# Graph attention with an expert layer: the router of chunks 0 to 13 moved into the attention stage

## The chip, the cores and the metric

One core of a Trainium2 chip runs one program. The metric is the device time of one execution in microseconds; lower is better. The profile is one execution of the same program, taken by the hardware profiler. PE is TensorE, DVE is VectorE, ACT is ScalarE, POOL is GpSimd, and SP is the engine that issues most DMAs.

## What is computed

The reference takes x (8192 x 256) and an adjacency matrix of 8192 x 8192 integers:

```python
x = x + gnn(layernorm(x), W, a, adj)          # 4 heads of 64
x = x + ffn(layernorm(x), gamma, beta, Wr, br, W1, b1, W2, b2)

# gnn, per head:
e = leaky_relu(src[:, None] + dst[None, :], 0.2)
e = where(adj > 0, e, -inf); h = softmax(e) @ (x @ W)

# ffn: 8 experts, the two best per token
logits = xn @ Wr + br
top_vals, top_idx = top_k(logits, 2); w = softmax(top_vals)
y = sum over the 2 chosen e of w_e * (gelu(xn @ W1[e] + b1[e]) @ W2[e] + b2[e])
```

With exp of a leaky relu split in two products (one for a positive sum, one for a negative), attention needs no exp per pair: two matrices of 0 and 1 (pair is joined and sum positive; pair is joined and sum negative) are multiplied with rows of V that carry the factors.

## The kernel before

The tokens are cut into 16 chunks of 512 (`CH`), each of 4 tiles of 128 (`TILES`). Four stages follow each other, each with its own block of engine programs, and all engines meet between two stages.

**project** (from L86) normalises x, projects it, makes the factors and V, and stores the source scores by head in `s_dram`. It also starts the loads that attention needs first: two chunks of source rows (`load_src`, L32), each [128, 4 heads, 512] broadcast to all partitions in one DMA, and three pieces of the adjacency matrix (`load_raw`, L38, a DMA transpose of a byte copy of it, which POOL writes with `cast_rows`).

**attend** (from L524) takes the chunks one by one. Within a chunk there are 16 quads `q` of four column tiles; `Q` counts all 256. Per quad:

- ACT (`steps`) makes 12 step matrices, for heads 0 to 2, of 128 x 512 with a Sigmoid of a very steep scale (L687). Every eighth quad (`by_act`, Q % 8 == 4) it also turns the adjacency piece into `A`, a matrix of 0 and 1 (L698).
- DVE makes the four step matrices of head 3 (`compare`, L730), `B` = step and A (`masks`, L751), `A` in the other quads (L741), and step xor B (`others`, L757).
- PE (`products`) multiplies in eight PSUM banks: banks 0 to 3 (one for each token tile) take B, banks 4 to 7 the others. It is 160 matmuls per quad (L844), half with B. All eight banks hold the sums of a whole chunk.

The program order of each engine is written out by hand. The rings are three buffers of `raw` (`RAWS`), three of `step` (`SETS`: ACT and DVE may not write the steps of quad Q before PE has used quad Q - 3), and two of A and B. At a chunk's end ACT reads the banks after its steps of quad 1 of the next chunk (`sums_out`, L706), and DVE, in quad 0, adds to them (L764); PE's quad 0 waits bank by bank for these sums. DVE then makes the denominators in quad 1 and weighs the sums in quads 2 to 4 (`post`). POOL adds the result to x in DRAM (`add`, L659) and casts the adjacency matrix eight times per chunk. SP issues each raw load when the A of three quads before is made; in quad 15 it waits for the chunk's last steps and loads the source rows of the chunk after the next (L35).

**route** (from L852) has all 16 chunks: it loads x1 rows, normalises them (`measure`, `root`, `normalise`), turns them (L1228), scores them with the router's weights (L1238), turns the scores to tokens (L1247), picks the two best experts in groups of two chunks (`choose`, `pick`), counts places for them with small matmuls (`positions`, `locate`), and scatters the normalised rows into regions of the experts in `slot_scratch` with one indirect DMA per tile (L1021). A row is 258 words: 256 values, the token's number, and one gate. There are two passes of scatters: after the first has landed ACT overwrites the gate with that of the second expert (L1082). At the end the tails of the regions are blanked and a table of tiles is stored (L1200 on).

**experts** (from L1285) takes 39 tiles of 512 slots: loads the rows and the weights of their expert, two layers of matmuls (L1543, L1557), a bias (L1500), weighing by the gate in the row (`weigh`, L1437), and an indirect DMA that adds to the output (L1400).

## Time and profile before

| | us |
|---|---|
| median of 3 runs | 2936.68 |
| lowest and highest | 2933.69, 2940.88 |
| the profiled execution | 2941.23 |
| its span, first to last instruction | 2939.5 |

| engine | busy us | share |
|---|---|---|
| PE | 2630.0 | 89% |
| DVE | 2504.3 | 85% |
| ACT | 2423.1 | 82% |
| POOL | 560.3 | 19% |

The page's second part cuts the span in 40 equal slices and gives busy tenths of each. Attention is the long stretch of nines, route the four or five slices with twos to sixes behind it, and the experts the rest:

```profile
PE   7869999999999999999999999999965509999997
ACT  6499999999999999999999999999943305566554
POOL 0000000000000000000000000000003663656565
```

### The profile page before, as it was taken

The page shows a single profiled execution, that of the slowest core. Times are in us where ns is not written, and L with a number is a line of the kernel's source. Part 1 is how long each engine was busy: PE and PEld are TensorE (multiplying, and loading weights), DVE is VectorE, ACT ScalarE, POOL GpSimd, SP SyncE. Part 2 cuts the span into 40 slices and gives each one's busy share as a digit, 9 for nine tenths or more (in the row PEclk, how much of TensorE's full clock was granted, in tenths as well). Part 3 has the DMA queues.
Part 4 walks back from the last instruction along what each step waited for, and adds up shares of the span by engine and source line. Part 5 has one row for each costly group of instructions (what it writes and reads, how often), then busy time and mean ns, then how long its engine had stood idle before and what let it go on. Part 6 is the DMA issues. An engine that isn't in the chain of part 4 may idle for free. (4 is left out here: it accounts for less than half of the span.)

```text
span 2939.5 us, 101694 instructions
## 1 busy us (share of the span) xinstructions
PE 2630.0 (89%) x44926; PEld 2473.2 (84%) x44926; DVE 2504.3 (85%) x3205; ACT 2423.1 (82%) x3931; POOL 560.3 (19%) x458
## 2 busy tenths in 40 slices
PE   7869999999999999999999999999965509999997
PEld 3669999999999999999999999999952208888886
DVE  6989989999999999989999999999964417777775
ACT  6499999999999999999999999999943305566554
POOL 0000000000000000000000000000003663656565
PEclk9989999999999999999999999999986659999999
DMA  6858667675766667666575666662222347877863
GB/s 148 108 102 159 90 92 89 82 85 76 96 78 80 82 83 95 72 82 81 80 96 67 89 81 83 80 87 37 46 62 91 111 153 179 179 177 176 182 163 86
DMA packets 416092, 300.13 MB, mean 102 GB/s; under 512 B 306428, under 2 KB 376452, under 8 KB 407108
## 3 DMA queue, kind: packets, MB, share of 16 engines
q0 software_dynamic: 43200, 109.24, 31.6%
q1 hardware_dynamic: 372452, 184.39, 29.8%
q8 instruction: 354, 5.80, 0.8%
q14 instruction: 86, 0.70, 0.1%
HBM read 385.01 MB, written 129.30 MB: 175 GB/s over the span
## 5 line engine op out<-in xcount | busy, mean ns | idle before, releaser
L687 ACT ACTIVATE g_step<-src,dsharp 128x512 fp8e4<-128x512 f32 x3072 | 1895.2, 713 | 11.9 <-PE g_acc L844 10.4
L844 PE MATMUL g_acc<-V,g_B 128*128 128x130 f16 (+1 forms) x20480 | 1009.1, 210 | 65.9 <-DVE g_B L751 39.6
L844 PEld LDWEIGHTS g_acc<-V,g_B 128*128 128x128 fp8e4 x20480 | 973.4, 97 | 76.7 <-issue 76.3
L844 PE MATMUL g_acc<-V,g_step 128*128 128x130 f16 (+1 forms) x20480 | 1003.3, 209 | 20.7 <-issue 20.3
L844 PEld LDWEIGHTS g_acc<-V,g_step 128*128 128x128 fp8e4 x20480 | 969.8, 97 | 23.4 <-issue 23.1
L751 DVE TENSOR_TENSOR g_B<-g_step,g_A 128x2048 uint32<-128x2048 uint32 x256 | 584.3, 2283 | 17.0 <-ACT g_A L698 7.3
L757 DVE TENSOR_TENSOR g_step<-g_B,g_A 128x2048 uint32<-128x2048 uint32 x256 | 584.3, 2282 | 1.1
L730 DVE TENSOR_SCALAR g_step<-src,ndst 128x512 fp8e4<-128x512 f32 x1024 | 427.0, 478 | 30.5 <-PE g_acc L844 28.9
L59 POOL DMA_DIRECT2D adj_scratch<-in_adj x128 | 116.7, 913 | 1740.7 <-DVE g_B L751 1671.5
L1400 POOL DMA_INDIRECT out<-e_y,e_rows x156 | 294.3, 1886 | 218.6 <-ACT e_y L1437 162.9
L741 DVE TENSOR_SCALAR g_A<-raw 128x2048 fp8e4<-128x2048 fp8e5 x224 | 272.6, 1217 | 0.0
L1452 ACT ACTIVATE e_hid<-e_psH,e_b1c 128x512 f32<-128x512 f32 x156 | 106.4, 682 | 97.6 <-PE e_psH L1543 97.2
L1557 PE MATMUL e_psY<-e_w2h,e_hidh 128*128 128x256 f32 x624 | 175.0, 280 | 0.0
L1557 PE MATMUL e_psY<-e_w2h,e_hidl 128*128 128x256 f32 x624 | 174.9, 280 | 0.0
L1557 PE MATMUL e_psY<-e_w2l,e_hidh 128*128 128x256 f32 x624 | 174.3, 279 | 0.0
L1021 POOL DMA_INDIRECT slot_scratch<-r_rows,r_slot x128 | 124.3, 971 | 98.8 <-ACT r_rows L1078 61.7
L1543 PE MATMUL e_psH<-e_xTh,e_w1h 128*128 128x512 f32 x312 | 130.3, 418 | 10.4 <-issue 6.1
L1437 ACT ACTIVATE e_y<-e_y,e_rows 128x256 f32<-128x256 f32 x156 | 66.7, 499 | 77.1 <-DVE e_y L1500 77.1
L1543 PE MATMUL e_psH<-e_xTh,e_w1l 128*128 128x512 f32 x312 | 124.1, 398 | 0.0
L1543 PE MATMUL e_psH<-e_xTl,e_w1h 128*128 128x512 f32 x312 | 123.9, 397 | 0.0
L1557 PEld LDWEIGHTS e_psY<-e_w2h,e_hidh 128*128 128x128 f32 x624 | 117.1, 188 | 7.1
L1557 PEld LDWEIGHTS e_psY<-e_w2l,e_hidh 128*128 128x128 f32 x624 | 117.0, 188 | 7.1
(173 smaller groups left out, 1857.3 us busy)
## 6 DMA issues: line engine op xcount, KB each, us to landing
adj_scratch<-in_adj POOLq DMA_DIRECT2D x128, 512.0 KB, 8.8
e_rows<-slot_scratch SPq DMA_DIRECT2D x39, 516.0 KB, 4.1
e_w1raw<-in_L_ffn_W SPq DMA_DIRECT2D x39, 512.0 KB, 5.2
e_w2raw<-in_L_ffn_W SPq DMA_DIRECT2D x39, 512.0 KB, 4.4
src<-src_scratch SPq DMA_DIRECT2D x16, 1024.0 KB, 11.3
p_xin<-in_x SPq DMA_DIRECT2D x16, 512.0 KB, 3.4
out<-g_sums POOLq DMA_DIRECT2D x16, 512.0 KB, 11.6
r_xs<-out SPq DMA_DIRECT2D x16, 512.0 KB, 4.2
```

Of the source, the lines that this page charges most:

```text
L59: pool.dma_start(to[c, m // (CASTS // 2), p0:p0 + P // (CASTS // 2)], adj.rearrange("(k p q) j -> k p q j", q=2, p=P // (CASTS // 2))[k]). ...
L687: last = nc.scalar.activation(step[Q % SETS][:, h, jj, :], src[c % 2][:, h, :], ACT.Sigmoid, bias=dsharp[:, QT * q + jj, h:h + 1], scale=S ...
L730: last = nc.vector.tensor_scalar(step[Q % SETS][:, LAST, jj, :], src[c % 2][:, LAST, :], ndst[:, tile:tile + 1], None, ALU.is_gt, saturate ...
L741: nc.vector.tensor_scalar(to, bits, 0.0, None, ALU.is_gt, saturate=False).then_inc(s_Adve, 1)
L751: nc.vector.tensor_tensor(words(B[Q % PAIR]), words(step[Q % SETS]), many(Q), ALU.bitwise_and).then_inc(s_B, 1)
L757: nc.vector.tensor_tensor(words(step[Q % SETS]), words(B[Q % PAIR]), many(Q), ALU.bitwise_xor).then_inc(s_C, 1)
L844: last = nc.tensor.matmul(acc[:, bank, at:at + hi - lo], mask[:, h, jj, t * P:(t + 1) * P], rows[:, lo:hi], start=(q == 0 and jj == 0 and ...
L1021: nc.gpsimd.indirect_dma_start(out=slots, out_offset=bass.IndirectOffsetOnAxis(slot[:, k, t:t + 1], 0), in_=rows[:, t, :], in_offset=None) ...
L1400: nc.gpsimd.indirect_dma_start(out=out, out_offset=bass.IndirectOffsetOnAxis(rows[t % RING][:, j, D:D + 1].bitcast(U32), 0), in_=y[k][:, j ...
L1452: copy(hid[n % RING][:, :], psH[n % AHEAD][:, :], ACT.Gelu, bias=b1c[t % 2][:, m:m + 1]).then_inc(s_gelu, 1)
L1543: last = nc.tensor.matmul(psH[n % AHEAD][:, :], w[k][:, kd, m * P:(m + 1) * P], x[k][:, kd, :], start=(i == 0), stop=(i == len(products) - 1))
L1557: last = nc.tensor.matmul(psY[k][:, j, :], h[r][:, j * P:(j + 1) * P], w[k][:, m, :], start=(m == 0 and i == 0 and j % 2 == 0), stop=(m == ...
```

## The change

The router of chunks 0 to 13 is done inside the attention stage, two chunks behind; chunks 14 and 15 stay in `route`, which now has `NC = 2`.

- **Source rows** are loaded head by head into six places of [128, 512] (`SEATS`, `seat`, `load_head`) instead of two of [128, 4, 512]. Head 3 and head 0 of the next chunk are loaded in quad 4, heads 1 and 2 in quad 15. ACT's steps run head by head, and wait for the row of each head.
- **Raw pieces** have two buffers instead of three. ACT makes A once per chunk (Q % 16 == 8) instead of twice.
- **In quads 11 to 15** of chunk c the x1 rows of chunk c - 1 are loaded (q 11), DVE measures them (q 12), POOL takes the root with 14 small operations (`root`, three Newton steps) and DVE normalises them (q 15).
- **In quads 0 to 5** of the chunk after, PE turns the rows behind the products of banks 0 to 3 (into banks 6 and 7), ACT reads them into two free source places, PE scores them into bank 5, and the order of the banks in quad 0 is 0, 1, 2, 3, 4, 6, 7, 5. Logits (q 1) and places (q 3) come in the unused columns of banks 0 and 1. DVE picks in quad 2. ACT reads the places and writes both gates in quad 5. POOL works out the slots and scatters the eight row tiles in quad 6.
- **One scatter pass:** a row has 260 words, with the first expert's rank and both gates in it. The table has a third row with each tile's expert as a rank, and DVE picks the gate in the experts stage with three small operations per tile (`gates`).
- All constants of the router are made by POOL at the start of attention, before ACT and PE begin.

```diff
-    rows = s_dram.rearrange("(u h) n -> u h n", u=1)[:, :, c * CH:(c + 1) * CH].broadcast_to([P, H, CH])
-    sp.dma_start(ahead["src"][c % 2][:, :, :], rows).then_inc(ahead["src_loaded"][c % 2], 16)
+def seat(c, h, H):
+    return H * c + (0 if h == H - 1 else h + 1)
+def load_head(sp, s_dram, ahead, c, h, H):
+    at = seat(c, h, H)
+    row = s_dram[h:h + 1, c * CH:(c + 1) * CH].broadcast_to([P, CH])
+    sp.dma_start(ahead["src"][at % SEATS][:, :], row).then_inc(ahead["src_loaded"][at % SEATS], 16)
...
-    RAWS, SETS, PAIR = 3, 3, 2
+    RAWS, SETS, PAIR = 2, 3, 2
...
-            return Q % 8 == 4
+            return Q % QUADS == 8
...
# SP, attention
-                if q == QUADS - 1 and c + 2 < NC:
-                    sp.wait_ge(s_step, QUADS * (c + 1))
+                if q == 4 and 1 <= c < NC - 1:
+                    sp.wait_ge(s_step, QUADS * c)
+                    if c >= LATE:
+                        sp.wait_ge(s_rlgps, c - LATE + 1)
+                    load_head(sp, s_dram, ahead, c + 1, LAST, H)
+                    load_head(sp, s_dram, ahead, c + 1, 0, H)
+                if q == 11 and 1 <= c <= ROUTED:
+                    sp.wait_ge(s_out, 16 * c)
+                    if c >= 2:
+                        sp.wait_ge(s_rsc, 16 * 2 * TILES * (c - 1))
+                    for b in range(2):
+                        sp.dma_start(rows[:, 2 * b:2 * b + 2, 0:D], x1_v[c - 1, :, b]).then_inc(s_rx, 16)
+                if q == QUADS - 1 and c + 1 < NC:
                     sp.wait_ge(s_cmp, QUADS * (c + 1))
-                    load_src(sp, s_dram, ahead, c + 2, H)
+                    load_head(sp, s_dram, ahead, c + 1, 1, H)
+                    sp.wait_ge(s_head, c + 1)
+                    load_head(sp, s_dram, ahead, c + 1, 2, H)
...
# POOL, attention
+            def root(r):
+                pool.wait_ge(s_raggr, r + 1)
+                done(ts(v[:, :], meanvar[:, :, 1], 1.0 + LN_EPS, LN_EPS * LN_EPS, ALU.mult, ALU.add))
+                done(ts(rstd[:, :].bitcast(U32), v[:, :].bitcast(U32), -0.5, ROOT_MAGIC, ALU.mult, ALU.add))
+                for n in range(ROOT_STEPS):
+                    done(tt(vyy[:, :], rstd[:, :], rstd[:, :], ALU.mult))
+                    done(tt(vyy[:, :], vyy[:, :], v[:, :], ALU.mult))
+                    done(ts(vyy[:, :], vyy[:, :], -0.5, 1.5, ALU.mult, ALU.add))
+                    last = tt(rstd[:, :], rstd[:, :], vyy[:, :], ALU.mult)
...
+                if r >= 0 and q == 4:
+                    locate(r)
+                if c and q == 6:
+                    add(c - 1)
+                    if r >= 0:
+                        pool.wait_ge(s_rgate, r + 1)
+                        scatter()
+                if 1 <= c <= ROUTED and q == 12:
+                    root(c - 1)
...
# ACT, attention
-            act.wait_ge(s_half, 1)
+            act.wait_ge(s_rconst, 7)
+            act.wait_ge(s_rsmall, 64)
...
+                steps_of(Q, 0)
+                if routing and q == 2:
+                    rows_turned(c)
+                elif routing and q == 3:
+                    logits_read(c)
+                elif routing and q == 5:
+                    places_read(c)
+                steps_of(Q, 1)
+                if routing and q == 2:
+                    scored(c)
+                steps_of(Q, 2)
...
# DVE, attention, at the end of a quad
+                if c >= LATE - 1 and q == 2:
+                    choose(c + 1 - LATE)
+                if 0 <= c < ROUTED and q == 12:
+                    measure(c)
+                if 0 <= c < ROUTED and q == 15:
+                    normalise(c)
...
# PE, attention, ahead of the products of a bank
+                if (q, bank) == (0, 4):
+                    turn_rows(c)
+                elif (q, bank) == (0, TURNED[0]):
+                    score_rows(c)
+                elif (q, bank) == (0, SCORED):
+                    pe.wait_ge(s_rscore, r + 1)
+                elif (q, bank) == (1, LOGITS + 1):
+                    logits_by_token(c)
+                elif (q, bank) == (2, LOGITS):
+                    pe.wait_ge(s_rlg, r + 1)
+                elif (q, bank) == (3, PLACES + 1):
+                    positions(c)
+                elif (q, bank) == (4, PLACES):
+                    pe.wait_ge(s_rplc, r + 1)
...
# route
-    NT, NC, KD = N // P, N // CH, D // P
+    NT, NC, KD = LATE * TILES, LATE, D // P
...
# experts, DVE, ahead of the bias
+                tt(gate[k][:, :], given[:, :, D + 2], given[:, :, D + 3], ALU.subtract).then_inc(s_gate, 1)
+                nc.vector.scalar_tensor_tensor(out=gate[k][:, :], in0=given[:, :, D + 1], scalar=mine[:, t:t + 1],
+                                               in1=gate[k][:, :], op0=ALU.is_equal,
+                                               op1=ALU.mult).then_inc(s_gate, 1)
+                tt(gate[k][:, :], gate[k][:, :], given[:, :, D + 3], ALU.add).then_inc(s_gate, 1)
```

## Rows read from the trace of the kernel before

**Rows 1.** Windows: stretch, its length, busy us of each engine, PE clock, DMA share, GB/s.

```profile
671.20:796.20 125.00, 120.90 (x2560) 119.84 (x2560) 118.99 (x127) 124.68 (x205) 8.86 (x9) 1.00 0.64 83
...
2190.00:2350.00 160.00, 83.93 (x298) 35.82 (x298) 75.18 (x320) 51.68 (x96) 75.00 (x89) 0.66 0.32 105
```

**Rows 2.** Timeline of POOL (start, us, engine, line): route's beginning, last scatter, experts' beginning.

```profile
2183.18 0.20 POOL L65 MEMSET r_ident<- 128x128 f32 x1 [5.93 <-POOLq L543]
...
2415.20 0.96 POOL L1021 DMA_INDIRECT slot_scratch<-r_rows,r_slot  x1 [0.30 <-issue]
2420.82 0.20 POOL L65 MEMSET e_ident<- 128x128 f32 x1 [4.66 <-POOLq L871]
```

**Rows 3.** Waits in 300 to 2160: who for whom, total us, times, longest.

```profile
DVE g_sums L764 <- ACT g_sums L706: 51.3, 14, 4.1
...
DVE g_step L730 <- PE g_acc L844: 25.5, 45, 3.0
```

**Rows 4.** Timeline around one chunk's end (in brackets the idle time before, and its releaser).

```profile
1134.30 36.87 ACT L687 ACTIVATE g_step<-src,dsharp 128x512 fp8e4<-128x512 f32 x60
...
1156.49 0.36 SPq L35 DMA_DIRECT2D src<-src_scratch  x1
...
1171.07 2.25 ACT L706 ACTIVATE g_sums<-g_acc 128x260 f32<-128x260 f32 x8
1171.47 1.17 DVE L764 TENSOR_TENSOR g_sums<-g_sums,g_acc 128x195 f32<-128x195 f32 x4 [3.90 <-ACT g_sums L706]
...
1175.82 1.67 DVE L730 TENSOR_SCALAR g_step<-src,ndst 128x512 fp8e4<-128x512 f32 x4
...
1177.41 2.28 DVE L751 TENSOR_TENSOR g_B<-g_step,g_A 128x2048 uint32<-128x2048 uint32 x1
1179.61 1.22 DVE L741 TENSOR_SCALAR g_A<-raw 128x2048 fp8e4<-128x2048 fp8e5 x1
...
1180.74 2.28 DVE L757 TENSOR_TENSOR g_step<-g_B,g_A 128x2048 uint32<-128x2048 uint32 x1
```

**Rows 5.** Timeline of route: turned rows, scores, picks, measuring, normalising.

```profile
2207.65 1.42 ACT L1055 ACTIVATE r_xT<-r_psX,r_cols 128x512 f32<-128x512 f32 x2
...
2208.01 1.09 PE L1228 MATMUL r_psX<-r_ident,r_rows 128*128 128x128 f32 x8
...
2209.12 1.88 PE L1238 MATMUL r_psS<-r_xT,r_wr 128*8 128x512 f32 x4
...
2211.04 0.68 ACT L1066 ACTIVATE r_score<-r_psS,r_br 8x512 f32<-8x512 f32 x1 [1.98 <-PE r_psS L1238]
...
2211.83 0.22 DVE L1147 TENSOR_REDUCE r_best<-r_logits 128x8 f32<-128x64 f32 x1 [6.70 <-ACT r_logits L1071]
...
2214.88 1.40 DVE L1111 BATCH_NORM_STATS2 r_stats<-r_xs 128x6 f32<-128x256 f32 x4
...
2216.90 1.38 DVE L1125 TENSOR_SCALAR r_rows<-r_xs,r_meanvar,r_rstd 128x256 f32<-128x256 f32 x4
```

**Rows 6.** Groups by line: busy us, mean ns, idle before and its releaser.

```profile
L698 ACT ACTIVATE g_A<-raw,g_half 128x2048 fp8e4<-128x2048 fp8e5 x32 | 63.8, 1994 | 0.0
...
L1500 DVE TENSOR_TENSOR e_y<-e_psY,e_b2b 128x1024 f32<-128x1024 f32 x39 | 47.7, 1224 | 66.7 <-PE e_psY L1557 66.7
```

**Rows 7.** Timeline of POOL at attention's start, and of POOL and DVE in route.

```profile
157.93 0.10 POOL L662 MEMSET g_half<- 128x1 f32 x1 [80.52 <-POOLq L96]
...
2191.65 0.14 POOL L997 IOTA r_rev<- 128x8 f32 x1 [7.64 <-issue]
...
2191.88 1.88 DVE L1125 TENSOR_SCALAR r_rows<-r_xs,r_meanvar,r_rstd 128x256 f32<-128x256 f32 x4
...
2192.32 0.24 POOL L1011 IOTA r_rows<- 128x64 uint32 x1
```

**Rows 8.** DMA issues: KB each, median us from issue to landing.

```profile
src<-src_scratch SPq DMA_DIRECT2D x16, 1024.0 KB, 11.3
...
raw<-adj_scratch SPq DMA_TRANSPOSE x256, 8.0
```

More of the change, by code:

```diff
@@ new lines, in scatter, with locate @@
+            def scatter():
+                for k in range(2):
+                    for t in range(TILES):
+                        nc.gpsimd.indirect_dma_start(out=slots,
+                                                     out_offset=bass.IndirectOffsetOnAxis(slot[:, k, t:t + 1], 0),
+                                                     in_=rows[:, t, :], in_offset=None).then_inc(s_rsc, 16)
+            def locate(r):
+                pool.wait_ge(s_rplc, r + 1)
+                done(tt(place[:, :, :], place[:, :, :], run[:, :].unsqueeze(1).broadcast_to([P, TILES + 1, NE]),
+                        ALU.add))
+                for k, chosen in enumerate((first, second)):
+                    done(tt(tmp[:, :, :], chosen[:, :, :], place[:, 0:TILES, :], ALU.mult))
+                    folded(slot_f[:, :], tmp)
+                    done(nc.gpsimd.tensor_copy(slot[:, k, :], slot_f[:, :]))
+                done(nc.gpsimd.iota(rows[:, :, D].bitcast(U32).rearrange("p (b q) -> p b q", b=2),
+                                    pattern=[[2 * P, 2], [1, 2]], base=CH * r, channel_multiplier=2))
+                nc.gpsimd.tensor_copy(run[:, :], place[:, TILES, :]).then_inc(s_rrun, 1)
+                pool.wait_ge(s_rrun, r + 1)
@@ L673, in _ @@
+            add(NC - 1)
+            pool.wait_ge(s_rsc, 16 * 2 * TILES * ROUTED)
             pool.wait_ge(s_out, 16 * NC)
@@ L676, in _, with steps_of @@
         def _(act):
+            def steps_of(Q, h):
+                c, q = Q // QUADS, Q % QUADS
+                if q == 0:
+                    src_ready(act, c, h)
+                    act.sem_inc(s_carry, 1)
+                for jj in range(QT):
+                    last = nc.scalar.activation(step[Q % SETS][:, h, jj, :], src_of(c, h)[:, :], ACT.Sigmoid,
+                                                bias=dsharp[:, QT * q + jj, h:h + 1], scale=SHARP, saturate=False)
+                if h == LAST - 1:
+                    last.then_inc(s_step, 1)
+                elif h == 0 and q == QUADS - 1 and c + 1 < NC:
+                    last.then_inc(s_head, 1)
@@ L828, in products @@
             def products(c, turn, q):
-                for bank in range(NB):
+                banks = FIRST_QUAD if q == 0 and c >= LATE else range(NB)
+                for bank in banks:
                     term, t = bank // TILES, bank % TILES
                     mask = (B[q % PAIR], step[(turn + q) % SETS])[term]
+                    if c >= LATE:
+                        router(c, q, bank)
                     if bank == 0:
@@ L1194, in _ @@
             normalise(NC - 1)
-            for g in range(NG - 2, NG):
+            for g in range(max(0, NG - 2), NG):
                 choose(g)
@@ L1280, in _, with experts @@
             by_token(NC - 1)
-            for g in range(NG - 2, NG):
+            for g in range(max(0, NG - 2), NG):
                 positions(g)
-def experts(nc, slots, table, NS, gamma, beta, w1, b1, w2, b2, out):
+def experts(nc, carrier, slots, table, NS, gamma, beta, w1, b1, w2, b2, out):
     N, DO = out.shape
```

429 lines of the change are left out of this document (313 added, 116 removed).

## The prediction

> **What bounds the kernel now.** I read the windows of the trace first. One chunk of the attention stage (the stretch 671.20 to 796.20) takes 125.0 us. ScalarE (ACT) is busy 124.68 us of it, TensorE (PE) 120.90 and VectorE (DVE) 118.99, at a granted clock of 1.00 [rows 1]. So ACT sets the chunk, PE is 4 us behind it and DVE 6 us. There are 16 such chunks. The route stage after them is the opposite case: in the stretch 2190 to 2350 no engine is busy for more than 83.93 of 160 us [rows 1]. It begins at 2183.18 and the experts begin at 2420.82, 237.6 us in all [rows 2]. So the question is what 14 routers cost inside a stage with three nearly full engines, against what leaves a stage that is half empty.
>
> The waits of 300 to 2160 say where DVE's 6 us lie: 51.3 us in 14 times before its sums (3.7 a chunk), because ACT's sums come late, and 25.5 us in 45 times before the comparisons, for PE [rows 3]. The timeline at one chunk's end shows the order: ACT's sums at 1171.07, DVE's first four at 1171.47 after 3.90 us idle [rows 4]. ACT writes those sums after two more quads of steps, so it cannot give them earlier than the ring of three step buffers lets it run.
>
> **Route stage.** It keeps two chunks instead of 16. Before, the first pick of two chunks stands at 2211.83 [rows 5], 28.65 us after the stage begins. With all roots ahead of the turning and no third chunk between, I take 25 (estimate; the bound from above is 28.65). The picks of eight tiles run 3.05 us for 13 small operations (2211.83 to 2214.88 [rows 5]), one copy more gives 3.3. The positions and places are 7 more such steps and a few small matmuls: 2.5. Scattering can thus begin at +31. It has 16 indirect DMAs at 0.96 + 0.30 = 1.26 us; 15 spacings are 18.9; from the last issue at 2415.20 to the next stage at 2420.82 are 5.6 [rows 2]. Together 55.5 to 55.7. Blanking the tails and the table run beside the scatter. The gain is 237.6 - 55.7 = **181.9 us**, at worst 178. The half-empty stage also had gates written by a second pass that waited for the first pass's scatters; that goes with it.
>
> **Attention, per routed chunk, engine by engine.**
> ACT loses one of two mask conversions (A), 1.99 us each [rows 6]. It gains two reads of turned rows (1.42 together), the scores (0.68) [rows 5] and four tiny activations, at most as long together as the scores. I charge 0.6 for them. Net +0.7: 124.7 becomes 125.4 busy.
> PE gains eight transposes (1.09), four score matmuls (1.88) [rows 5], and about 0.7 for logits and positions. That is +3.6: 120.9 becomes 124.5.
> DVE gains one A (1179.61 to 1180.74, 1.13 [rows 4]); 14 pick steps, at most 3.3 as above with half the elements, I take 3.1; measuring (2214.88 to 2216.90 less a reciprocal, 1.84); normalising 1.38 [rows 5]. Together +7.4: 119.0 becomes **126.4**. DVE becomes the fullest engine.
>
> Do the holes take it? Of DVE's 6 us idle, the normalising at q 15 and the measuring at q 12 fall ahead of the hole before the sums, and can use its 3.7. The pick falls at q 2, behind the sums, where DVE is already late: comparison 1175.82, masks 1177.41, A 1179.61 [rows 4]. A quad of products is 120.90/16 = 7.5 us of PE. Walking the first quads with T as the end of PE's last product of the old chunk, near ACT's sums at 1171.07: banks 0 to 3 end at T+4.1, the transposes at T+5.2. ACT finished head 0 of its third quad at T+4.0 (its sums, then four steps at 36.87/60 = 0.61 us [rows 4]), so it waits 1.3 us with its heads 1 and 2 queued behind, for which DVE's masks wait in turn, and reads the rows until T+6.75. PE has had bank 4 by T+6.15, waits until T+6.9, and ends its quad near T+11.5, where the products alone would end at T+7.5. Then DVE has 8.3 us and, with the pick, 11.4 us of work in quads of 7.5. PE waits some 0.4 to 0.8 us for masks in three quads. DVE's pick waits for the logits with the next comparison queued behind it, but by the walk they are there 5 us earlier. So all three engines pass the same delays on to each other. I leave 1.5 us of idle time on DVE, and add what GpSimd takes from it.
>
> GpSimd (POOL) gets some 27 small operations per chunk (the root 14, the places 13). The trace has nothing like that beside DVE in attention. Bound from below: nothing, if they never meet. A gain is excluded, since nothing is taken from POOL there. Bound from above: in the route stage DVE's four normalising operations take 1.88 us at 2191.88, against 1.38 at 2216.90, and the first runs beside POOL's iotas and memsets [rows 5, 7]. If each of 27 operations held DVE for the 0.24 us of the longest iota there, that were 6.5 us. I take 0.1 each, a little under the 0.14 of the short iota [rows 7], since the operations are small and not each meets a DVE operation that it can hold: 2.7 us.
>
> Chunk: 126.4 + 1.5 + 2.7 = 130.6, against 125.0: **+5.5 us, 14 times, +77**. Bounds: +1.4 (126.4 with nothing on top) and +11.5 (126.4 with 6.5 and 3.7 on top, 136.6). Chunks 0 and 1 have no router and an A less on ACT: -1.5 each, -3.
>
> The Trainium skill, "SBUF — State Buffer", section "SBUF: two separate sides", says that GpSimd and VectorE arbitrate for a shared port pair by an exclusive lock. The lock matters when VectorE runs a two-port mode, or two SBUF inputs against a GpSimd read; the loser blocks for the whole instruction. The masks read two tiles, so by that rule the time would be nearer rival B's 2894 than 2838. The 1.88 against 1.38 us agrees with it in direction.
>
> **Stage start.** POOL now makes all constants before ACT and PE start, where it made one column at 157.93. In the route stage its first iota stood 7.64 us idle behind its memsets [rows 7]. The same kind of iota stands here for the first time since the all-reduce. With the memsets before it and the selection after it that is **+9 us** (bounds 0 and 10; I take the whole, as ACT and PE both wait for the last constant). Four small loads hide behind it.
>
> **Queues.** SP's queue now has waits for the scatters (s_rsc), for the sums added to x1 (s_out), for the logits (s_rlgps) and for head 0 (s_head) in front of later raw loads. Eight scatters at 1.26 are 10 us from q 6 on; the wait is at q 11, some 30 us later: nothing. The raw ring goes from three to two. A transpose lands 8.0 us after issue [rows 8]; two quads less an A are 14.5 us, so it is hidden, with 6 us of slack. The source row loads move: before, 1024 KB landed in 11.3 us [rows 8], issued at 1156.49 [rows 4], some 14 us before ACT's sums. Now two heads are loaded there, and two at q 4 with a whole chunk of slack. The first of the late pair goes out at about ACT's end of the chunk less 2 us and is needed 2.5 us after that end: 4.5 us for 256 KB, a quarter of 11.3 being 2.8. Nothing, if it is not queued behind a transpose. Its price otherwise is rival C.
>
> **Experts.** Three tiny operations per tile on DVE (some 0.6 us), ahead of the bias, where DVE stood idle 66.7 us in 39 times, 1.7 each [rows 6]. Hidden; without cover 39 x 0.6 = 23 us. I take 0. Rows wider by 8 of 1032 bytes: nothing.
>
> **Sum.** The profiled span is 2939.5. Without the routed chunks' term it becomes 2939.5 + 9 - 3 - 181.9 = 2763.6; with their 77 it is 2840.6. The run around it took 2941.23 and the median is 2936.68, so 2.8 comes off: **2838 us**.
>
> **The rivals.**
> A, the holes take nearly all: chunk +1.4. For it: DVE's sum alone is only 126.4, and 3.7 us of its hole is right where the new work falls. Against: the pick has no hole. 2763.6 + 19.6 - 2.8 = **2780**. Chance 0.17.
> B, POOL holds DVE for its whole operations: +9.5 (the middle of 7.5 and 11.5). For it: 1.88 against 1.38; against: POOL's operations here are shorter than those. 2763.6 + 133 - 2.8 = **2894**. Chance 0.2.
> C, the late source heads land behind the transpose issued just before them: 8.0 + 2.8 from there instead of 2.8, so ACT waits some 5 us at each chunk. ACT then has 125.4 + 1.3 + 5.1 = 131.8, plus a coupling loss of 1: +8, **2873**. Chance 0.13. DMA engines are not full there; two transposes in flight are.
> D, slower than before: raw loads cannot follow with two buffers. The cycle is landing + A 1.13 + some 0.3 of semaphores for two quads. The gain left, 181.9 - 6 = 176, is spent over 256 quads at 0.69 us each, that is quads of 8.5 instead of 7.8, which needs a landing of 15.6 us throughout. The median is 8.0; a chunk moves 83 GB/s x 125 us = 10 MB now [rows 1] and routing adds about 1.5. At 16 us it gives 2936.7 + 256 x 0.2, some **2988**. Chance 0.04.
> E, the start does not pay what I charge: the constants cost nothing and the route stage is 50 long: 2838 - 9 - 5.5 = **2824**, inside the forecast's own range.
>
> **How the numbers follow.** Forecast (with E) 0.46, own range 2808 to 2868 (+3.4 to +7.6 a chunk); A 0.17, B 0.2, C 0.13, D 0.04. The range for 8 in 10 reaches into A at 2785 and past B's middle to 2900. A measurement tells about 0.3% (9 us) from no change. Faster by more: 0.94; within: 0.02; slower: 0.04.
>
> **What would show it.** The attention stage's chunks: DVE busy 126 to 129 of about 130.5. DVE's wait before the sums falls from 3.7 us to under 1.5. POOL's small operations beside DVE's masks: if the spacing of masks to A (2.20 now, 1177.41 to 1179.61 [rows 4]) rises, B. ACT waiting on a source load at q 0: C. DVE waiting on raw: D. The route stage at 55 us. ACT's first step 9 us later. It is wrong most easily in the per-chunk term, which is multiplied by 14.

## The result: slower, and where the time went

The kernel before took 2938.61 us (median of 4 runs), the changed one 3015.64 (3004.99 to 3049.56, 4 runs). The ratio is 1.0287 with an interval of 1.0252 to 1.0323: slower, where the prediction had 2838 us and gave slower a chance of 0.04. The profiled span is 3006.5 us, 67.0 more than the 2939.5 of before. A run that lies more than 1.5% above the fastest of its kernel (e2 and e6 below have one each) is left out of the medians and ratios.

The page of the changed kernel, in its first two parts (busy time of each engine; the span in 40 slices, in tenths):

```profile
PE 2628.8 (87%) x44989; PEld 2501.2 (83%) x44989; DVE 2538.3 (84%) x3382; ACT 2380.8 (79%) x3919; POOL 1358.0 (45%) x842
...
PE   7769899897998989898989797989699936999997
...
POOL 0000036462536452636464645546462613666665
```

Two things changed in the slices. The stretch of nines of attention now has sevens and eights in it, and POOL, idle there before, is busy for half of it: 1358.0 us against 560.3, for 14 routers of small work. The hole of the route stage has shrunk from four slices to two.

The timeline of POOL in the changed kernel gives the borders of the stages (start, length, engine, line; in brackets the idle time before and its releaser):

```profile
2440.56 0.20 POOL L76 MEMSET r_ident<- 128x128 f32 x1 [7.76 <-POOLq L563]
...
2491.60 0.20 POOL L76 MEMSET e_ident<- 128x128 f32 x1 [3.68 <-POOLq L1219]
```

Route starts at 2440.56 instead of 2183.18 and lasts 51.0 us instead of 237.6 [rows 2]. So the route stage gave back 186.6 us (forecast 181.9), the experts another 3.8, and attention became 257.4 us longer, where I had forecast 83 (77 + 9 - 3).

The timeline of ACT shows how it is spread. It reads the sums of chunks 0, 1 and 14 here:

```profile
311.99 2.25 ACT L926 ACTIVATE g_sums<-g_acc 128x260 f32<-128x260 f32 x8
...
440.61 2.25 ACT L926 ACTIVATE g_sums<-g_acc 128x260 f32<-128x260 f32 x8
...
2297.87 2.25 ACT L926 ACTIVATE g_sums<-g_acc 128x260 f32<-128x260 f32 x8
```

The first sums come 16.4 us later than before (at 295.60 there). Chunk 1 takes 128.6 us, and the 13 chunks from there to chunk 14 take (2297.87 - 440.61) / 13 = 142.9 each, against 125.0 [rows 1] and a forecast of 130.6. That is 3.6 + 13 x 17.9 = 236 of the 257. The difference between chunk 1 and the later ones is a first clue: chunk 1 measures and normalises rows like the others, but no scatters of an earlier chunk lie ahead of its loads. (It has no turning of rows and no picks either, so it is no more than a clue.)

The windows view over one such chunk (its length, busy us of PE, PE's loads, DVE, ACT and POOL, PE's clock, DMA share, GB/s):

```profile
1151.10:1294.90 143.80, 127.39 (x2584) 125.09 (x2582) 124.63 (x155) 124.15 (x208) 75.89 (x44) 0.94 0.55 80
```

DVE is busy 124.63 us and ACT 124.15, near the 126.4 and 125.4 that the prediction had counted. But the chunk is 19 us longer than either. No engine is the bound. All stand together for a part of it, and the granted clock is 0.94 where it was 1.00; PE's 127.39 us are above the 124.5 that the prediction had counted.

The waits of 300 to 2160 in the changed kernel (who, for whom, us in total, times, longest) and, of the same kernel, SP's own:

```profile
POOL n_small L776 <- DVE n_tmp L1071: 198.7, 13, 21.7
ACT g_step L848 <- PE g_acc L1191: 177.4, 43, 22.1
DVE n_tmp L1067 <- DMA n_rows<-out: 151.3, 11, 22.2
PE g_acc L1191 <- DVE g_B L972: 138.8, 23, 20.4
...
DVE g_sums L985 <- ACT g_sums L926: 35.8, 13, 4.1
...
ACT g_step L848 <- DMA src<-src_scratch: 27.7, 14, 4.7
```

```profile
SPq L740 <- DMA slot_scratch<-n_rows,n_slot: 125.1, 12, 18.8
```

The first four of these rows have the same longest time of 20 to 22 us. They are one event: DVE waits for the x1 rows that it is to measure (151.3 us in 11 times), PE waits for DVE's masks, ACT for PE, and POOL for DVE. Behind it stands SP, which waits 125.1 us in 12 times for the scatters of the chunk before, ahead of the load of those rows. The wait before DVE's sums, by contrast, fell only from 51.3 to 35.8 us [rows 3]. There is a second, smaller wait for a DMA: ACT for a source row, 27.7 us in 14 times.

One event in full. The timeline of POOL:

```profile
1210.94 6.82 POOL L790 DMA_INDIRECT slot_scratch<-n_rows,n_slot  x1 [0.30 <-issue]
1218.07 6.82 POOL L790 DMA_INDIRECT slot_scratch<-n_rows,n_slot  x1 [0.30 <-issue]
1225.19 6.82 POOL L790 DMA_INDIRECT slot_scratch<-n_rows,n_slot  x1 [0.30 <-issue]
...
1233.81 2.32 POOL L790 DMA_INDIRECT slot_scratch<-n_rows,n_slot  x1 [0.30 <-issue]
1236.44 2.61 POOL L790 DMA_INDIRECT slot_scratch<-n_rows,n_slot  x1 [0.30 <-issue]
1239.05 1.33 POOL L70 DMA_DIRECT2D adj_scratch<-in_adj  x2
1242.59 0.95 POOL L70 DMA_DIRECT2D adj_scratch<-in_adj  x1 [2.21 <-DVE g_B L972]
...
1262.79 5.86 POOL L780 TENSOR_TENSOR n_small<-n_small 128x4 f32<-128x4 f32 x1
```

The timeline of SP in the same stretch:

```profile
1241.43 1.25 SPq L742 DMA_DIRECT2D n_rows<-out  x2
1242.73 32.03 SPq L54 DMA_TRANSPOSE raw<-adj_scratch  x4
```

And that of DVE:

```profile
1216.77 1.66 DVE L951 TENSOR_SCALAR g_step<-src,ndst 128x512 fp8e4<-128x512 f32 x4
1218.36 2.28 DVE L972 TENSOR_TENSOR g_B<-g_step,g_A 128x2048 uint32<-128x2048 uint32 x1
1220.56 1.21 DVE L962 TENSOR_SCALAR g_A<-raw 128x2048 fp8e4<-128x2048 fp8e5 x1
1221.69 2.27 DVE L978 TENSOR_TENSOR g_step<-g_B,g_A 128x2048 uint32<-128x2048 uint32 x1
1223.89 1.66 DVE L951 TENSOR_SCALAR g_step<-src,ndst 128x512 fp8e4<-128x512 f32 x4
...
1259.56 1.41 DVE L1067 BATCH_NORM_STATS2 n_tmp<-n_rows 128x6 f32<-128x256 f32 x4 [13.93 <-DMA n_rows<-out]
```

The eight scatters of quad 6 begin at 1206 and end at 1239, some 33 us, where the prediction gave them 10. SP can issue the row load only at 1241.43. The casts that stood behind the scatters in POOL's queue go out between 1239 and 1244, around it, and DVE has the rows 18 us after their issue. It stands 13.93 us. The windows view over that stand:

```profile
1245.60:1259.60 14.00, 7.62 (x163) 7.44 (x160) 0.07 (x2) 14.00 (x24) 0.00 (x0) 0.85 1.02 136
```

The DMA engines are full in it (share 1.02, against 0.55 over the chunk), and PE's granted clock is 0.85. So the rows are late twice over: issued late, and slow to land. That the casts make the landing slow fits this row, but no run tests it by itself.

The three long scatters end at 1217.76, 1224.89 and 1232.01, each 1.0 us after a block of four comparisons of DVE has begun (1216.77, 1223.89, 1231.02), and each lasts one quad of DVE (7.12 us) less the gap of 0.30. So these three wait through the masks, the making of A and the xor, and get in at the next comparisons. The small operation at 1262.79 does the same: 5.86 us for a product of 128 x 4 values, where others of its size take 0.32. Not every scatter waits for the comparisons: the one at 1233.81 begins within the masks and ends after 2.32 us, while the xor runs.

From the page's fifth part (busy us, mean ns, idle before) in the changed kernel:

```profile
L972 DVE TENSOR_TENSOR g_B<-g_step,g_A 128x2048 uint32<-128x2048 uint32 x256 | 584.5, 2283 | 24.1 <-issue 21.4
...
L790 POOL DMA_INDIRECT slot_scratch<-n_rows,n_slot x112 | 419.7, 3748 | 34.1 <-issue 34.1
...
L780 POOL TENSOR_TENSOR n_small<-n_small 128x4 f32<-128x4 f32 x42 | 189.3, 4506 | 3.3
```

A scatter takes 3.75 us in the mean, against 0.96 in the route stage of before [rows 2]. DVE's masks take 2283 ns, as before (2.28 [rows 4]). So one of the two engines holds the other, but it is DVE that holds POOL, the opposite of the prediction's rival B.

### The profile page after: what moved, and what is told of

Its sections match the earlier page's. It is cut to its first block and busy times, and to the rows that moved or that the text cites. A ratio compares the mean times of both kernels' runs of the same rounds, so it can differ in the third digit from the quotient of the medians.

```text
span 3006.5 us, 102567 instructions
## 1 busy us (share of the span) xinstructions
PE 2628.8 (87%) x44989; PEld 2501.2 (83%) x44989; DVE 2538.3 (84%) x3382; ACT 2380.8 (79%) x3919; POOL 1358.0 (45%) x842
## 5 line engine op out<-in xcount | busy, mean ns | idle before, releaser
L1191 PE MATMUL g_acc<-V,g_B 128*128 128x130 f16 (+1 forms) x20480 | 1045.6, 213 | 236.8 <-DVE g_B L972 173.2
L1191 PEld LDWEIGHTS g_acc<-V,g_B 128*128 128x128 fp8e4 x20480 | 1007.7, 99 | 245.3 <-issue 244.5
L972 DVE TENSOR_TENSOR g_B<-g_step,g_A 128x2048 uint32<-128x2048 uint32 x256 | 584.5, 2283 | 24.1 <-issue 21.4
L978 DVE TENSOR_TENSOR g_step<-g_B,g_A 128x2048 uint32<-128x2048 uint32 x256 | 585.4, 2287 | 0.6
L70 POOL DMA_DIRECT2D adj_scratch<-in_adj x128 | 99.8, 781 | 918.1 <-DVE g_B L972 860.7
L790 POOL DMA_INDIRECT slot_scratch<-n_rows,n_slot x112 | 419.7, 3748 | 34.1 <-issue 34.1
L962 DVE TENSOR_SCALAR g_A<-raw 128x2048 fp8e4<-128x2048 fp8e5 x240 | 292.5, 1219 | 6.6 <-issue 6.6
L780 POOL TENSOR_TENSOR n_small<-n_small 128x4 f32<-128x4 f32 x42 | 189.3, 4506 | 3.3
L1067 DVE BATCH_NORM_STATS2 n_tmp<-n_rows 128x6 f32<-128x256 f32 x56 | 19.7, 414 | 151.3 <-DMA n_rows<-out 151.3
L1771 ACT ACTIVATE e_y<-e_y,e_gate 128x256 f32<-128x256 f32 x156 | 66.8, 499 | 73.0 <-DVE e_y L1850 73.0
```

The lines of the kernel that those rows point to most:

```text
L780: done(tt(vyy[:, :], vyy[:, :], v[:, :], ALU.mult))
L790: nc.gpsimd.indirect_dma_start(out=slots, out_offset=bass.IndirectOffsetOnAxis(slot[:, k, t:t + 1], 0), in_=rows[:, t, :], in_offset=None) ...
L962: nc.vector.tensor_scalar(to, bits, 0.0, None, ALU.is_gt, saturate=False).then_inc(s_Adve, 1)
L972: nc.vector.tensor_tensor(words(B[Q % PAIR]), words(step[Q % SETS]), many(Q), ALU.bitwise_and).then_inc(s_B, 1)
L978: nc.vector.tensor_tensor(words(step[Q % SETS]), words(B[Q % PAIR]), many(Q), ALU.bitwise_xor).then_inc(s_C, 1)
L1191: last = nc.tensor.matmul(acc[:, bank, at:at + hi - lo], mask[:, h, jj, t * P:(t + 1) * P], rows[:, lo:hi], start=(q == 0 and jj == 0 and ...
```

## The experiments

Theory: the scatters are slow because DVE is full, SP's wait for them makes the row load late, and all engines stand; beside it late source heads cost some 5 us a chunk. Rivals: the row load is slow by itself (rival 1); the scatters are slow because of the DMA traffic (rival 2); the new work itself costs more than counted (rival 3; the expectation of e2 calls it rival 2). Ratios below are to the kernel before, with their 95% interval.

**1. No wait for the scatters (e2_staged).** The x1 rows go into the buffer of the sums, which is free at that time, so that SP needs no wait. The scatters stay as they are.

```diff
-                    if c >= 2:
-                        sp.wait_ge(s_rsc, 16 * 2 * TILES * (c - 1))
...
-                        sp.dma_start(rows[:, 2 * b:2 * b + 2, 0:D], x1_v[c - 1, :, b]).then_inc(s_rx, 16)
+                        sp.dma_start(staged[:, 2 * b:2 * b + 2, :], x1_v[c - 1, :, b]).then_inc(s_rx, 16)
...
# ACT, before it reads the next sums into that buffer
+                    if bank == 0 and 1 <= c <= ROUTED:
+                        act.wait_ge(s_rnrm, c)
...
# DVE, before it normalises into rows
+                if r:
+                    dve.wait_ge(s_rsc, 16 * 2 * TILES * r)
```

> The x1 rows go into the buffer of the sums, which is free then, instead of the row buffer that the scatters still read; SP's wait for the scatters at q 11 goes, the load stays at q 11. Theory (SP's queue stands behind the scatters, and DVE behind the load): DVE's wait for the rows falls from 151 us in all to under 50, and the time from 3006 to 2860 to 2900 us. Rival 1 (the load is slow by itself, 17 us to landing, whatever it waits for): DVE's wait stays over 100 us, the time over 2950. Rival 2 (the chunk is long because POOL's small operations and DVE's own new work fill it): no change, 3000.

2886.7 us (2870, 2887 and 2908; a fourth run took 2941), 0.983 [0.976, 0.990]. One wait moved, and the kernel that was 2.9% slower than the one before is 1.7% faster: 129 us less. The scatters are as slow as in the changed kernel, and DVE's wait for rows is gone from the list of waits. The page:

```profile
L790 POOL DMA_INDIRECT slot_scratch<-n_rows,n_slot x112 | 425.4, 3798 | 34.1 <-issue 34.1
```

So most of what was lost is not the slow scatter itself but who waits for it in order.

**2. The same with the load two quads earlier (e3_staged_q9).** `q == 11` becomes `q == 9`.

> As e2, with the load at q 9 instead of q 11. Theory: with two more quads (16 us) no wait for the rows is left, the chunk is 129 to 131 us, the time 2845 to 2865 us. Rival 1 (the load is slow by itself): it lands 16 us earlier as well, so this run is faster than e2 by over 60 us. Rival 2: no change, 3000.

2891.2 us, 0.983 [0.981, 0.985], the same as e2 within the noise, and above the 2845 to 2865 that I had expected. With the wait gone, the rows come early enough at quad 11 too. Rival 1 is out. What is left is no wait for the rows; ACT waits 48.7 us in 14 times for source rows here (300 to 2160).

**3. The scatters in four pairs (e4_spread).** On top of e3, two scatters each behind the casts of quads 6, 8, 10 and 12.

```diff
+            LOTS = {6: 2, 8: 2, 10: 2, 12: 2}
...
-                        scatter()
+                if c and r >= 0 and q in LOTS:
+                    scatter(q)
```

> As e3, with two scatters behind each of the casts of q 6, 8, 10 and 12 instead of eight in q 6. If the casts that pile up behind eight scatters cost time (through DMA engines that are full when row loads or transposes are issued), this is 5 to 20 us faster than e3. If only the wait for the rows mattered, it is within 5 us of e3. If the root at q 12 now comes late behind two scatters, DVE's wait for it at q 15 (8 us in all) grows and the run is slower by up to 50 us.

2870.6 us, 0.977 [0.975, 0.979], 20.6 us faster than e3. The mean scatter in attention fell from 3619 to 2689 ns. Fewer scatters now stand in a row across the masks, and no casts pile up behind them; which of the two gives the 20 us is not shown. From the sums of chunk 1 to those of chunk 14 a chunk takes (2155.13 - 442.00) / 13 = 131.8 us. That is 1.2 over the forecast of 130.6, with ACT still waiting 37.1 us in 17 times for source rows. Rival 3 is out: the new work costs what was counted.

**4. Masks and xor in four pieces (e6_split).** In the changed kernel, DVE's two long operations of quads 7 to 11 are cut by head. If POOL gets in between two instructions of DVE, the scatters become short.

```diff
-                nc.vector.tensor_tensor(words(B[Q % PAIR]), words(step[Q % SETS]), many(Q),
-                                        ALU.bitwise_and).then_inc(s_B, 1)
+                heads = H if 7 <= Q % QUADS <= 11 else 1
+                n = H // heads
+                for h in range(heads):
+                    last = nc.vector.tensor_tensor(words(B[Q % PAIR])[:, h * n:h * n + n], words(step[Q % SETS])[:, h * n:h * n + n],
+                                                   many(Q)[:, h * n:h * n + n], ALU.bitwise_and)
+                last.then_inc(s_B, 1)
...
# the same for the xor
```

> The changed kernel as it is, but DVE's two long operations of the masks (2.28 us each) are split in four by head in quads 7 to 11. If DVE's long operations keep POOL's descriptors waiting, a scatter falls from 3.75 us to under 2.5, SP's wait for the scatters (125 us) and DVE's for the rows (151 us) fall by more than half, and the time by 60 to 120 us, less some 25 us for the extra starts on DVE. If scatters are slow because the DMA engines are busy, they stay at 3.7 us and the run is slower by 10 to 30 us.

3071.6 us (3056 to 3098), 1.046 [1.040, 1.053], and my expectation missed. The profiled execution was a fourth and the longest one (3127 us), so its totals are a direction only. The groups of 300 to 2160:

```profile
L790 POOL DMA_INDIRECT slot_scratch<-n_rows,n_slot x88 | 438.9, 4987 | 26.8 <-issue 26.8
...
L1075 DVE BATCH_NORM_STATS2 n_tmp<-n_rows 128x6 f32<-128x256 f32 x48 | 16.8, 412 | 232.6 <-DMA n_rows<-out 232.6
```

The scatters became longer (4987 ns), and so did DVE's wait for rows. Of the 55 scatters from 430 to 2160 that took over 5 us, 21 ended in the comparisons, 23 a further 0.2 us behind them and 11 while DVE stood idle; none ended further into the pieces. So more borders are not more openings, and the pieces make DVE fuller. I sharpened the theory to this: what lets POOL in is a stretch in which DVE idles or runs its comparisons. Experiment 8 shows that this is not the whole rule.

**5. DVE idles 2 us a quad (e9_short_xor).** In the changed kernel, with its SP wait.

```diff
-                nc.vector.tensor_tensor(words(step[Q % SETS]), words(B[Q % PAIR]), many(Q),
-                                        ALU.bitwise_xor).then_inc(s_C, 1)
+                n = 1 if 7 <= Q % QUADS <= 11 else QT * CH // 4
+                nc.vector.tensor_tensor(words(step[Q % SETS])[:, :, 0:n], words(B[Q % PAIR])[:, :, 0:n],
+                                        many(Q)[:, :, 0:n], ALU.bitwise_xor).then_inc(s_C, 1)
```

> The changed kernel as it is, but in quads 7 to 11 DVE leaves out nearly the whole xor (one word per head is done), so that it stands idle some 2 us in each of these quads; the step matrices there are not what they should be, and the output isn't. If scatters wait for DVE to leave the port (the scatter needs a stretch in which DVE is idle or compares), a scatter falls from 3.75 us to under 2, SP's wait for the scatters (125 us) and DVE's for the rows (151 us) nearly vanish, and the time is 2830 to 2880 us. If the DMA engines hold the scatters, they stay at 3.7 us and the time over 2960.

2865.8 us (2 runs), 0.975 [0.973, 0.978]. The kernel leaves out nearly the whole xor in quads 7 to 11, so its second products there are not those of attention; it is there for its times. PE and ACT have their full work, the DMA traffic is that of the changed kernel, and only DVE has a hole in five quads of 16. The groups of 300 to 2160:

```profile
L780 POOL TENSOR_TENSOR n_small<-n_small 128x4 f32<-128x4 f32 x42 | 212.8, 5066 | 3.3
L790 POOL DMA_INDIRECT slot_scratch<-n_rows,n_slot x104 | 167.4, 1610 | 31.7 <-issue 31.7
...
L1068 DVE BATCH_NORM_STATS2 n_tmp<-n_rows 128x6 f32<-128x256 f32 x56 | 19.6, 412 | 0.0
```

Scatters of 1610 ns, and no wait for rows: they are done before SP comes to its wait. The root's operations in quads 12 to 15, where the xor is whole, are as slow as before. So rival 2 is out, and DVE's occupancy is shown as the cause of the long scatters. The time by itself is no price for them, since DVE also has some 2 us less work in each of 80 quads. The row load itself now lands in 8.8 us instead of 17.3 (the medians of the DMA view).

**6. The room alone (e5_no_routing).** `LATE = 16`: raw ring of two, six source places, one A by ACT, constants at the start, one scatter pass. But all 16 chunks are routed in the route stage.

> The changed kernel with the lag set to 16 chunks: no router in attention, all 16 chunks in the route stage with one pass of scatters, but six places for source rows, two raw buffers, one A by ACT and all constants at the start. It prices the room that was made. Theory (room is nearly free): start +9, chunks 124 to 126 us, attention's end at 2192 to 2200 instead of 2183. Rival (source heads that come late and transposes with two buffers cost what the chunks grew): chunks 129 us or more, attention's end past 2240. The route stage with one pass: 128 scatters of 1.27 us are 163 us, so 200 to 215 us instead of 237.6. Time 2910 to 2930 us by the theory.

3008.0 us, 1.024 [1.022, 1.025]. A kernel in which nothing is moved is almost as slow as the changed one. My theory (2910 to 2930 us) missed, and the rival held (chunks of 129 us or more, attention's end past 2240: it is 2267.10). The chunks take (2130.35 - 312.33) / 14 = 129.9 us. Its route stage, 227.5 us with one pass of scatters, was expected at 200 to 215: the one pass alone saves only 10 of 237.6 us. The timelines of SP and of ACT at one chunk's end:

```profile
1195.91 8.65 SPq L54 DMA_TRANSPOSE raw<-adj_scratch  x2
1204.61 3.33 SPq L46 DMA_DIRECT2D src<-src_scratch  x2
```

```profile
1189.58 18.81 ACT L847 ACTIVATE g_step<-src,dsharp 128x512 fp8e4<-128x512 f32 x30
1213.43 12.37 ACT L847 ACTIVATE g_step<-src,dsharp 128x512 fp8e4<-128x512 f32 x20 [5.04 <-DMA src<-src_scratch]
```

SP issues the pair of late heads behind the transposes of the last quads, and ACT stands 5.04 us for it; over 300 to 2160 it is 66.0 us in 17 times. The DMA view over 1190 to 1230 has this pair's median from issue to landing:

```profile
src<-src_scratch SPq DMA_DIRECT2D x2, 256.0 KB, 9.0
```

Over the 15 such pairs up to 2160 the median is 8.6 us. That is the prediction's rival C, in mechanism and size.

**7. Late heads ahead of the transpose (e7_heads_first).** On top of e4, in quad 15 the two head loads stand before the raw load instead of behind it.

```diff
+                if q == QUADS - 1 and c + 1 < NC:
+                    sp.wait_ge(s_cmp, QUADS * (c + 1))
+                    load_head(sp, s_dram, ahead, c + 1, 1, H)
+                    sp.wait_ge(s_head, c + 1)
+                    load_head(sp, s_dram, ahead, c + 1, 2, H)
                 if Q + RAWS < TOTAL:
                     turn(Q + RAWS)
...
# the same five lines go from behind it
```

> As e4_spread, with the late pair of source heads issued before the raw load of quad 15 instead of behind it. ACT waits 37 us in 17 times for them in e4. If they are late because they stand behind the transpose, that wait falls under 10 us and the time by 10 to 30 us against e4 (2870). If ACT's wait only takes the place of another wait, the wait falls and the time stays within 5 us.

2822.4 us, 0.962 [0.959, 0.964]: 48.2 us less than e4, where I had expected 10 to 30. The timeline of SP, the pair's landing (DMA view over 1170 to 1215), and the timeline of ACT:

```profile
1186.08 1.03 SPq L46 DMA_DIRECT2D src<-src_scratch  x2
1189.42 17.04 SPq L54 DMA_TRANSPOSE raw<-adj_scratch  x3
```

```profile
src<-src_scratch SPq DMA_DIRECT2D x2, 256.0 KB, 3.6
```

```profile
1176.73 29.89 ACT L852 ACTIVATE g_step<-src,dsharp 128x512 fp8e4<-128x512 f32 x48 [0.61 <-PE g_acc L1199]
1206.52 2.27 ACT L932 ACTIVATE g_sums<-g_acc 128x260 f32<-128x260 f32 x8
```

ACT runs through the chunk's border without a wait for a row. The first sums come at 304.25 instead of 312.94, a chunk takes (2104.79 - 429.90) / 13 = 128.8 us, and the route stage begins at 2250.01.

**8. The comparisons in two pairs (e8_interleave).** On top of e4, DVE makes two comparisons, then masks and A, then the other two, so that POOL finds an opening twice a quad.

```diff
# compare(Q, part) makes only the comparisons named in part
-                    compare(Q + 1)
+                    compare(Q + 1, (0, 1))
                 masks(Q)
                 if Q + 1 < TOTAL and not by_act(Q + 1):
                     make_A(Q + 1)
+                if Q + 1 < TOTAL:
+                    compare(Q + 1, (2, 3))
```

> As e4_spread, with DVE's four comparisons of a quad split in two pairs, one before the masks and one between A and the xor. No work is added. In the changed kernel's trace POOL's long waits end within 1 us of the start of the comparisons. If POOL gets in only there, two stretches per quad let two operations through: scatters fall from 2.69 us to under 2.2 and the root's 5.9 us steps to 3.5. If a stretch of 0.8 us is too short for a scatter of 0.96, they rise over 4 us. The time changes by under 15 us either way, since in e4 nobody waits long for POOL.

2858.9 us, 0.973 [0.971, 0.975], 11.7 us below e4. POOL's timeline, and DVE's in the same stretch:

```profile
1209.93 2.13 POOL L779 TENSOR_TENSOR n_small<-n_small 128x4 f32<-128x4 f32 x1
1212.14 1.06 POOL L780 TENSOR_TENSOR n_small<-n_small 128x4 f32<-128x4 f32 x1
```

```profile
1211.92 1.22 DVE L970 TENSOR_SCALAR g_A<-raw 128x2048 fp8e4<-128x2048 fp8e5 x1
```

The longest of the small operations in this stretch take 2.1 us instead of 5.9, and the scatters 2420 ns in the mean instead of 2689 (I had expected under 2200). The work of DVE is the same, only its order differs, so it is that order which sets how long POOL waits. But the comparisons are not the only opening: the first of the two operations ends at 1212.06, 0.14 us after the making of A has begun, the second 0.14 us after a comparison has. From 430 to 2160, 34 small operations of some 2.1 us began within the masks and ended just behind the start of A, and 31 began within the xor and ended just behind the start of the comparisons.

**9. Constants awaited where they are used (e10_start).** On top of e7: ACT and PE wait for the router's constants only at the first routed chunk.

```diff
-            act.wait_ge(s_rconst, 7)
-            act.wait_ge(s_rsmall, 64)
+            act.wait_ge(s_rconst, 3)
...
+                if r == 0:
+                    act.wait_ge(s_rconst, 7)
+                    act.wait_ge(s_rsmall, 64)
...
# the same for PE
```

> As e7_heads_first, with ACT waiting at the start only for the constant that it needs, and for the others, like PE, when the first chunk is routed. Theory: ACT's first step comes 9 us earlier (158 instead of 167), and all of it reaches the end: 2811 to 2816 us against 2822. Rival (the first raw pieces are late anyway): under 3 us gained.

2818.9 us, 0.959 [0.957, 0.961]. The first sums come at 297.07 instead of 304.25, but the route stage begins at 2250.68, not earlier than in e7. I had expected 2811 to 2816 us. Of 7.2 us, 3.5 are left in the median, which is within the spread of the runs, and none in the profiled border. What takes them back on the way stays open.

**10. Heads first in the changed kernel (e11_heads_only).** The edit of e7 alone.

> The changed kernel with nothing but the order of SP's issues in quad 15: the late source heads before the raw load. From e4 to e7 the same edit took 3.0 us off each chunk. Theory (two separate causes that add): 3 to 4 us off each of 15 chunks, 2955 to 2970 us, with DVE's wait for the rows (151 us) still there. Rival (the late heads matter only when the rows come in time): within 10 us of the changed kernel (3008).

2984.6 us, 1.015 [1.012, 1.019]: 31.1 us less, between what my theory (2955 to 2970) and its rival (within 10 us) had. The waits of 300 to 2160:

```profile
DVE n_tmp L1067 <- DMA n_rows<-out: 186.4, 11, 21.1
```

DVE's wait for rows rose by 35 us, from 151.3 to 186.4. What the heads gave at the chunk's border was in part lost again in quad 12, where the rows still come by the pace of the scatters. 31 + 35 = 66 us is near the 67.5 that the same edit gives where no such wait stands behind it (next experiment), but above the 48.2 of e7; that the two parts simply add is not shown.

**11. Room alone, heads first (e12_room_heads_first).** The edit of e7 on e5.

> As e5_no_routing (the room is made, no routing in attention), with the late heads before the raw load. If the late heads are what the room costs (chunks of 129.9 us instead of 125.0), chunks fall to 125 to 126 us and the time by 55 to 75 us, to 2935 to 2955. If the ring of two raw buffers or DVE's additional A is the cost, chunks stay at 129 us and the time over 2990.

2940.5 us, 1.0007 [0.9998, 1.0017], 67.5 us less than e5. Chunks of (2060.71 - 305.17) / 14 = 125.4 us. So the raw ring of two, the seats and the lost A cost nothing worth naming, as forecast. The start (first sums +9.6) and the chunks (+5.6) are paid for the greater part by the one pass of scatters (route stage 227.6, -10.0), and by experts that are 2.5 shorter.

**12. All of them (e13_all).** e10 with the comparisons in two pairs.

> As e10_start, with the comparisons of a quad in two pairs as in e8_interleave (which gave 2859 against e4's 2871). POOL's long operations get shorter. If POOL's lateness still costs anything, 5 to 12 us less than e10; if that gain was only a shift of the late heads, which are no longer late, the same as e10 within 4 us.

2820.9 us, 0.961 [0.959, 0.962], no better than e10. So with the late heads gone, the shorter waits of POOL give nothing more; what made e8 11.7 us faster than e4 stays open. The fastest kernels of this study are e7, e10 and e13, within their noise of each other. e10 is 4.1% faster than the kernel before and 196.7 us faster than the changed one.

## Why the prediction was wrong

**The step that failed is in "Queues":** "Eight scatters at 1.26 are 10 us from q 6 on; the wait is at q 11, some 30 us later: nothing." I took the price of a scatter, 0.96 + 0.30 us, from the route stage, where DVE is busy for 75 of 160 us [rows 1], and used it in a stage where DVE has 119 of 125. Here a scatter took 3.75 us, eight of them some 32 us, and the margin of "some 30 us" was gone. With the wait in SP's in-order queue behind it, the load of the rows left late (SP stood 125.1 us for it, 10.4 a chunk) and landed in 17.3 us instead of the 8.8 and 8.9 that it takes in e9 and e4. DVE, whose queue has the next quad behind the measuring, then held PE and ACT. Taking away the wait gave 124 to 129 us (e3, e2), and spreading the scatters 21 more (e4).

**The second is in the same paragraph:** the late source pair costs "nothing, if it is not queued behind a transpose". It was queued behind one: the program order of SP in quad 15 says so, and I had only to read it. I had priced it about right as rival C (5 us at each chunk, with +8 a chunk 2873 in all) and gave it 0.13; e5's chunks are 4.5 us longer than e12's. By itself it was worth 67.5 us over the stage (e5 to e12), 48.2 in e4. In the changed kernel it was 31.1, while the wait for the rows grew by 35.

By its own steps:

- Route stage: 55.5 to 55.7 forecast, 51.0 measured, gain 186.6 against 181.9. Right, near rival E's 50.
- Stage start: +9. ACT's first step stands 9.0 us later (167.16 against 158.16). Right. But in e10 giving back 7.2 of it brings 3.5 in the median. The first sums stand 16.4 us later; with the heads first they stand 9.6 (e12) and 8.7 (e7) later, so the late heads account for the rest.
- Per-chunk work: +7.4 on DVE to 126.4, +0.7 on ACT to 125.4. Measured in the stretch of 143.8 us: 124.63 and 124.15. Chunks with both faults mended take 128.8 us, against 130.6 forecast: a little less than I had added. (130.6 - 125.0 is 5.6, not the 5.5 of the sum; over 14 chunks that slip is 1.4 us.)
- Rival A (+1.4 a chunk): too cheap. The mended kernel has +3.8.
- Rival B (POOL holds DVE): wrong direction. Masks 2283 ns against 2.28 us, comparisons 480 ns against 478, in chunks with 44 instructions on POOL where there were 9 [rows 1]. The 0.1 us charged for each of 27 operations was next to nothing, and the row it stood on (1.88 against 1.38 us beside iotas) was an exception: of the 64 normalising operations in that stage the median took 407 ns and the longest 837.
- Rival D (slower): right in sign, wrong in mechanism. Its raw loads followed well enough: e12 has the ring of two and chunks of 125.4.
- Experts +0: 3.8 us less. Nothing to see of the 0.6 us per tile.

With both queue faults mended and the scatters spread, the kernel comes out near the sum: e7 measures 2822 us against the 2838 forecast. The arithmetic of busy times was 16 us too high. What was missing was a price for the one resource that the trace of before hardly showed, POOL at work beside a full DVE, and I bounded it from one side only: what POOL does to DVE.

The prediction cited the Trainium skill's "SBUF — State Buffer", section "SBUF: two separate sides", for the lock. The same section has a warning that DMAs issued from GpSimd starve while VectorE holds the shared ports, since their descriptors cannot be written. It speaks against this change. It names VectorE's two-port modes as the cause; which of DVE's operations here run in one, no run shows. The trace agrees with the starving (0.96 to 3.75 us). It does not agree with a lock that is free again behind each instruction, since the longest waits go through three in a row. What I could have done from my own rows is to bound a scatter by one DVE quad: 8 x 7.8 = 62 us by the quads of before (125.0/16 = 7.8), an estimate with which the "nothing" at quad 11 could not have stood. The eight took some 32 us.

## What to carry to other kernels

Price an instruction from a stage where its neighbours are as busy as they will be, and price both directions of a conflict. A GpSimd-issued DMA beside a full VectorE took four times its time, so let nothing in an in-order queue wait for one with little slack. For every step that is moved, write down what stands ahead of it in its queue: two small loads moved ahead of one transpose in each chunk were worth 67 us. And build the "room" for a change by itself first: e5 would have shown a third of the trouble without any router in it.

## What was not expected of the hardware

- How long POOL waits depends on the order of DVE's operations and on when its own begins, and not simply on the borders between instructions. Of the 96 scatters from 430 to 2160 in the changed kernel 36 took over 5 us; 28 of these ended in the comparisons, seven 0.2 us behind them and one while DVE stood idle. But 21 others began within the masks, took 2 to 3.1 us and ended while the xor ran, and 12 small operations of 2.12 us ended 0.12 us after the making of A had begun. Cutting the masks and the xor in four made it worse (mean 4987 ns), and two comparisons in the middle made it better (2436 against 2789 ns, the pages of e8 and e4). What decides at which border POOL gets in stays open.
- DVE lost next to nothing to all of this: its masks took 2283 ns with and without it, the xor 2287 against 2282, the comparisons 480 against 478.
- Two loads of 256 KB issued right behind a DMA transpose on the same queue landed 8.6 us after their issue (e5, median of 15 pairs), ahead of it 3.5 us (e12). In e4 and e7 it was 5.3 against 4.0 us, and there the issue itself also stood 2.3 us later (17.2 instead of 19.5 us before ACT's sums). So both the place in the queue and the landing cost time.
